# A graph-network kernel: where a stage of copied rows is computed, and the order and slots of its last gather stage

**Trace summary.** One profiled execution on the slowest core, in us unless ns is written; L12 is line 12 of the kernel. 1 busy time (PEld: TensorE's weight loads), 2 busy tenths in 40 slices (PEclk: granted clock), 3 DMA queues, 4 the chain that ended last, 5 costly groups with the idle time before them and its releaser, 6 DMA issues.

```text
span 2638.5 us, 30999 instructions
## 1 busy us (share of the span) xinstructions
PE 1917.3 (73%) x7398; PEld 1222.4 (46%) x7398; DVE 1735.4 (66%) x6542; ACT 1085.1 (41%) x3008; POOL 1377.2 (52%) x1388
## 2 busy tenths in 40 slices
PE   3989999839953442676788669999946556559993
PEld 2988888827731111565454334444411111125552
DVE  5544444467769765998788758888834444458773
ACT  0222222217633333454455536666633333324332
POOL 4777777700025775000777516666655444407776
PEclk9566566655556576555788979999965555556555
DMA  4555555453334553344688643333337766623441
GB/s 154 153 163 160 155 158 152 143 202 133 121 117 113 149 158 95 116 147 149 208 259 259 225 117 114 109 114 107 99 115 232 236 210 199 208 91 100 118 140 45
DMA packets 255479, 398.63 MB, mean 151 GB/s; under 512 B 80999, under 2 KB 97536, under 8 KB 255172
## 3 DMA queue, kind: packets, MB, share of 16 engines
q1 hardware_dynamic: 204340, 307.86, 36.5%
q0 software_dynamic: 43904, 75.95, 10.8%
q10 hardware_dynamic: 7056, 12.85, 1.3%
HBM read 225.25 MB, written 178.97 MB: 153 GB/s over the span
## 4 chain that ended last, share of the span: by engine, by line
DVE 20%; ACT 12%; issue 12%; DMA 7%; POOL 6%; PE 2%; SPq 0%; POOLq 0%; ACTq 0%; DVEq 0%
DMA out_dram<-xT 6%; POOL out_dram L661 5%; ACT outr L717 4%; DVE stats L671 3%; DVE msg L1898 3%; DVE big L1851 2%; DVE G L1145 2%; ACT big L1790 2%; ACT xT L1327 2%; DVE z L1637 2%; ACT msg L1671 2%; DVE mv L680 1%; DVE z L1500 1%; DVE z L1867 1%; DVE z L1645 1%
## 5 line engine op out<-in xcount | busy, mean ns | idle before, releaser
L655 POOL DMA_INDIRECT ring<-in_x_dram,idx x392 | 377.8, 964 | 147.4 <-issue 118.3
L717 ACT ACTIVATE outr<-z,rn 128x128 f32<-128x128 f32 x784 | 322.6, 483 | 302.3 <-DMA out_dram<-outr,idx 107.0
L655 POOL DMA_INDIRECT ring<-x_t,idx x280 | 268.8, 960 | 337.9 <-SPq L299 208.9
L655 POOL DMA_INDIRECT ring<-hidden_e,idx x196 | 192.0, 979 | 299.5 <-DVE idx L1358 242.2
L661 POOL DMA_INDIRECT x_t<-outr,idx x196 | 234.3, 1195 | 217.2 <-ACT outr L717 170.9
L1928 PE MATMUL bank<-DB,z 20*128 20x512 f32 x196 | 202.4, 1134 | 150.8 <-ACT z L1941 150.8
L1145 DVE TENSOR_TENSOR_SCAN G<-cont,G,bank 64x512 f32<-64x512 uint8 (+1 forms) x192 | 240.6, 1253 | 40.4 <-PE bank L1208 33.8
L661 POOL DMA_INDIRECT out_dram<-outr,idx x196 | 194.9, 994 | 119.5 <-ACT outr L717 61.3
L1208 PE MATMUL bank<-ident,msg 128*64 128x128 f32 (+1 forms) x588 | 154.1, 417 | 69.7 <-DVE msg L1130 66.8
L1017 DVE BATCH_NORM_STATS2 stats<-ring 128x6 f32<-128x128 f32 x196 | 42.7, 281 | 244.9 <-DMA ring<-in_x_dram,idx 244.9
L1298 PE MATMUL bank<-table,hT 128*128 128x391 bf16 x196 | 92.6, 473 | 152.9 <-DVE hT L1342 152.9
(11 more groups left out here) (384 smaller groups left out, 4441.5 us busy)
## 6 DMA issues: line engine op xcount, KB each, us to landing
hT<-in_x_dram SPq DMA_DIRECT2D x194, 256.0 KB
x_t<-outr SPq DMA_DIRECT2D x98, 256.0 KB, 2.4
x_e<-outr SPq DMA_DIRECT2D x98, 256.0 KB, 2.0
xload<-x_e SPq DMA_DIRECT2D x98, 256.0 KB, 2.8
x_t<-xload SPq DMA_DIRECT2D x48, 512.0 KB, 3.5
out_dram<-xT SPq DMA_DIRECT2D x73, 256.0 KB
xsrc_e<-ring SPq DMA_DIRECT2D x49, 256.0 KB, 2.6
xd_e<-ring ACTq DMA_DIRECT2D x49, 256.0 KB, 2.9
```

The costliest lines, as they stand in the source:

```text
L655: nc.gpsimd.indirect_dma_start(to(c), None, table, bass.IndirectOffsetOnAxis(ap=idx[:, kind, (g + 1) * GT + c:(g + 1) * GT + c + 1].bitcas ...
L717: ins = nc.scalar.activation(to[:, k, :], frm[:, k, :], ACT.Identity, bias=sc[:, k, 1:2], scale=sc[:, k, 0:1])
```

**Starting point.**

- time, median of 3: 2639.61 us (2635.01 to 2651.67)
- the profiled execution's own time: 2640.3 us
- its span: 2638.5 us
- PE busy, share of the span: 1917.3 us, 73%
- DVE busy: 1735.4 us, 66%
- ACT busy: 1085.1 us, 41%
- POOL busy: 1377.2 us, 52%
- mean granted clock of TensorE, share of full speed: 0.668
- DMA, mean over the span: 151 GB/s

**Computes.**

```python
# N=50000 nodes, E=25000 edges (src, dst; sorted by dst), F=128 features
x = _layernorm(x + gat2(x))        # layer 0: two attention layers
x = _layernorm(x + mean_gather(x @ W.T)[...] + b)         # layer 1
x = _layernorm(x + edge_mlp_mean_max_sum(x, edge_attr))   # layer 2
x = _layernorm(x + gat(x))         # layer 3: attention, one head
```

**Change tried.**

1. g on DVE: the dots of a group come before the sums of its quads.
2. g has eight output slots in place of four (the new ones are the row buffers `outr`, unused in g).
3. g on SP: quads are stored three behind the current one, ahead of the wait for the group's gather (before: two behind, after it).
4. g loads edge rows into four slots (`ring[:, :, 1]`) in place of two.
5. The rows of the isolated sources are made in d instead of e, with the same instructions, into `xT` in place of `msg`.

```diff
+        OQ = 8
+        go = oq + [outr[:, n] for n in range(RING)]
+        x3load = ring[:, :, 1]
...
+        sx = xTf[:, 0:2 * GE].rearrange("p (s e) -> p s e", s=2)
+
+        def local_tensor(pe):
...
+            def local(i, j):
+                g = RING * i + j
+                s = g % 2
+                wait(pe, f"s_ld{g % 4}", 16 * (g // 4 + 1))
+                need(pe, "s_ecT", g + 1)
+                need(pe, "s_row", g - 1)
+                nc.tensor.matmul(bank[5 + s][:], ident[:], dqf[:, g % 4, :], start=True, stop=False)
+                nc.tensor.matmul(bank[5 + s][:], hcT[g % 4], DB[0:GT * CN, :, :].rearrange("p t f -> p (t f)"),
+                                 start=False, stop=True).then_inc(S("s_mm"), 1)
+            return factors, local
...
+            def local(i, j):
+                g = RING * i + j
+                need(a, "s_mm", g + 1)
+                if g >= 2:
+                    wait(a, f"s_out{g % 2}", 16 * (g // 2))
+                for k in range(GT):
+                    ins = nc.scalar.activation(sx[:, g % 2, k * F:(k + 1) * F], bank[5 + g % 2][:, k * F:(k + 1) * F],
+                                               ACT.Copy, scale=alpha3[:, GT * g + k:GT * g + k + 1])
+                ins.then_inc(S("s_row"), 1)
+            return factors, local
...
-            pipeline(pe, [(0, turning(pe, tag, width)), (1, project)])
+            if tag == "d":
+                factors, local = local_tensor(pe)
+                pipeline(pe, [(0, turning(pe, tag, width)), (0, factors), (1, project), (1, local)])
+            else:
+                pipeline(pe, [(0, turning(pe, tag, width)), (1, project)])
...
-            groups(a, step)
+            if tag == "d":
+                factors, local = local_scalar(a)
+                pipeline(a, [(-1, factors), (1, local), (0, step)])
+            else:
+                groups(a, step)
...
-            pipeline(pe, [(0, turn), (0, factors), (1, project), (1, local)])
...
+            pipeline(pe, [(0, turn), (1, project)])
...
-            pipeline(a, [(-1, factors), (1, local), (0, step)])
+            groups(a, step)
...
             def summed(q):
-                node_sum(v, q, oq[(q - QC) % 4], bank[2 + q % 4])
+                node_sum(v, q, go[q % OQ], bank[2 + q % 4])
             for g in range(NG):
+                step(g)
                 for q in turns(g):
-                    if q - 1 >= QC:
+                    if q >= 1:
                         summed(q - 1)
-                step(g)
...
-                if k >= 4:
-                    a.wait_ge(S(f"go_out{k % 4}"), 32 * (k // 4))
-                node_rows(a, q, dqf[:, k % DQ, :], oq[k % 4])
+                if k >= OQ:
+                    a.wait_ge(S(f"go_out{k % OQ}"), 32 * (k // OQ))
+                node_rows(a, q, dqf[:, k % DQ, :], go[k % OQ])
...
-            for q in range(QC, QC + 4):
-                node_load(q)
-            load(0)
-            load(1)
+            for g in range(RING):
+                load(g)
+                node_load(g)
             for g in range(NG):
                 for q in turns(g):
                     if q + 4 < NQD:
                         node_load(q + 4)
+                    if q >= 3:
+                        node_store(q - 3)
+                if g and g + 3 < NG:
+                    load(g + 3)
                 if g < NG - NR:
                     gathered(sp, "g", g, GT * 16)
                     sp.dma_start(edge_row(xs_e, g), ringf[:, g % RING, 0, :]).then_inc(S(f"g_out{g % RING}"), 16)
-                if g + 2 < NG:
-                    load(g + 2)
-                for q in turns(g):
-                    if q - 2 >= QC:
-                        node_store(q - 2)
...
-            linear_sync(sp, "d", xd_e, x1_e, False, "_z")
-            barrier(sp)
-            linear_sync(sp, "e", x1_e, x2_e, False, "_z", also=e_local_sync(sp))
+            linear_sync(sp, "d", xd_e, x1_e, False, "_z", also=local_sync(sp))
             for s in range(2):
                 sp.wait_ge(S(f"s_out{s}"), 16 * len(range(s, NG, 2)))
+            barrier(sp)
+            linear_sync(sp, "e", x1_e, x2_e, False, "_z")
```

More of the change, by code:

```diff
@@ L1482, in c_sync, with factors, local_scalar, local_sync @@
                 wait(sp, f"c_out{j}", 16 * (BODIES + (j == 0)))
+        sx = xTf[:, 0:2 * GE].rearrange("p (s e) -> p s e", s=2)
+        def local_tensor(pe):
+            def factors(i, j):
+                g = RING * i + j
+                need(pe, "s_ecT", g - 1)
+                nc.tensor.transpose(bank[4 + 3 * (g % 2)][0:GT * CN, 0:P], ecov[:, four(g), :].rearrange("p t k -> p (t k)"),
+                                    ident[:]).then_inc(S("s_tr"), 1)
+            def local(i, j):
[8 more added lines that the diff above has]
+            return factors, local
+        def local_scalar(a):
+            def factors(i, j):
+                g = RING * i + j
+                need(a, "s_tr", g + 1)
+                need(a, "s_mm", g - 3)
+                nc.scalar.activation(hcT[g % 4], bank[4 + 3 * (g % 2)][0:GT * CN, 0:P], ACT.Copy).then_inc(S("s_ecT"), 1)
+            def local(i, j):
+                g = RING * i + j
+                need(a, "s_mm", g + 1)
[6 more added lines that the diff above has]
+            return factors, local
+        def local_sync(sp):
+            def load(i, j):
+                g = RING * i + j
+                need(sp, "s_mm", g - 3)
+                sp.dma_start(dqf[:, g % 4, :], edge_row(xsrc_e, g)).then_inc(S(f"s_ld{g % 4}"), 16)
+            def store(i, j):
+                g = RING * i + j
+                need(sp, "s_row", g + 1)
+                sp.dma_start(edge_row(x3s_e, g), sx[:, g % 2, :]).then_inc(S(f"s_out{g % 2}"), 16)
+            return (0, load), (3, store)
         def attend_vector(v, tag, frm, width, rev):
@@ L1891, in step @@
             def step(g):
-                j, s = g % RING, g % 2
-                wait(v, f"g_ld{s}", 16 * (g // 2 + 1))
+                j = g % RING
+                v.wait_ge(S(f"gx{j}"), 16 * (g // RING + 1))
                 gathered(v, "g", g, GT * 16)
@@ L1896, in step @@
                     for k in range(GT):
-                        frm = g_rows(g)[:, k, :] if n else xload[:, s, k, :]
+                        frm = g_rows(g)[:, k, :] if n else x3load[:, j, k, :]
                         c.do(v.tensor_tensor_reduce(msg[:, n, k, :], frm, attb[:, n, :], 1.0, 0.0, ALU.mult, ALU.add,
@@ L1942, in g_scalar @@
                 a.wait_ge(S(f"dq{k % DQ}"), 32 * (k // DQ + 1 + len(range(k % DQ, NQD, DQ))))
-                if k >= 4:
-                    a.wait_ge(S(f"go_out{k % 4}"), 32 * (k // 4))
-                node_rows(a, q, dqf[:, k % DQ, :], oq[k % 4])
+                if k >= OQ:
+                    a.wait_ge(S(f"go_out{k % OQ}"), 32 * (k // OQ))
+                node_rows(a, q, dqf[:, k % DQ, :], go[k % OQ])
         def g_sync(sp):
             def load(g):
-                s = g % 2
-                need(sp, "g_dot", g - 1)
-                sp.dma_start(xloadf[:, s, :], edge_row(x3_e, g)).then_inc(S(f"g_ld{s}"), 16)
+                need(sp, "g_dot", g - 3)
+                sp.dma_start(x3load[:, g % RING].rearrange("p t f -> p (t f)"), edge_row(x3_e, g)) \
+                    .then_inc(S(f"gx{g % RING}"), 16)
             def node_load(q):
@@ L1959, in node_store @@
                 need(sp, "o_row", q + 1)
-                quad_store(sp, q, oq[(q - QC) % 4], S(f"go_out{(q - QC) % 4}"))
-            for q in range(QC, QC + 4):
-                node_load(q)
-            load(0)
-            load(1)
+                quad_store(sp, q, go[q % OQ], S(f"go_out{q % OQ}"))
+            for g in range(RING):
+                load(g)
+                node_load(g)
             for g in range(NG):
@@ L1971, in g_sync @@
                     sp.dma_start(edge_row(xs_e, g), ringf[:, g % RING, 0, :]).then_inc(S(f"g_out{g % RING}"), 16)
-                if g + 2 < NG:
-                    load(g + 2)
-                for q in turns(g):
-                    if q - 2 >= QC:
-                        node_store(q - 2)
-            node_store(NQD - 2)
-            node_store(NQD - 1)
+            for q in range(NQD - 3, NQD):
+                node_store(q)
             for j in range(RING):
                 wait(sp, f"g_out{j}", 16 * len(range(j, NG - NR, RING)))
-            for s in range(4):
-                sp.wait_ge(S(f"go_out{s}"), 32 * len(range(s, NQD - QC, 4)))
+            for s in range(OQ):
+                sp.wait_ge(S(f"go_out{s}"), 32 * len(range(s, NQD, OQ)))
         block = ctx.enter_context(nc.Block())
```

**Outcome.** Faster: a run takes 4.5% less time than it did.

| | before | after |
|---|---|---|
| time, median of 10 | 2652.61 us | 2531.79 us (2516.92 to 2557.86) |
| ratio after to before | | 0.9553, 95% interval 0.952 to 0.9587 |
| span of the profiled execution | 2638.5 us | 2551.4 us |
| d, first edge-row store to e's first gather | 169.8 us | 217.7 us |
| e, first gather to f's first scatter | 319.4 us | 311.1 us |

The kernel is 4.5% faster. The ratios leave out slow runs, those over 1.5% above the fastest of the same kernel; the medians hold all runs. The stage rows are read from the starts of the first and last gathers, scatters and stores in the two traces. They account for the difference of the spans: +47.9 - 8.3 - 0.1 - 128.5 is -89.0 us; the rest, from the start to d and within h, is +1.9 us. The g row includes the end of f and the softmax ahead of h.

The account below looks back on a forecast made before the run. It took POOL's gathers and DMA transfers to bound the last gathers, POOL layer 1's stage, and DVE, with PE's added work, the attention stage. The terms -75 - 10 + 45 = -40 us gave 2600 us, range 2555 to 2650.

Parts of the forecast that it names:

- the wait for an output slot: Last gathers (g): ACT stands still 232.1 us until a stored output frees one of four slots; eight slots and earlier stores remove it.
- 6.2 us a group and 75 us in all: Last gathers (g): a group goes from 7.7 us to 6.2 us, minus 75 us for the stage.
- the 246 GB/s that another stage showed: Last gathers (g): layer 1's stage (e) ran at 246 GB/s against 213 here, which would give 6.7 us a group.
- The prediction's own first bound: Last gathers (g): POOL's gathers at 1.23 us each, 4.9 us a group, are left once ACT's wait is gone.
- plus 45 us: Attention stage (d): the local work moved in makes a group take 4.5 us instead of 3.5 to 3.7 us.
- PE's added work and the clock: Attention stage (d): PE gets 2.4 us more, needing 5.2 us a group, less what a clock above 0.50 gives back.
- The guess of an even 4.5 us a group: Attention stage (d): the time taken for each group after the move, giving plus 45 us.
- The danger that the prediction named: Attention stage (d): the clock stays at 0.50, a group takes over 6 us, plus 120 us; with g gaining only 50, about 2700 us.
- minus 10 us: Layer 1's stage (e): local work leaves ACT and PE; ACT's 5.1 us a group gives way to POOL's 4.9 us.
- Minus 75, minus 10, plus 45: Whole kernel: the terms for the last gathers, layer 1's stage and the attention stage, summing to -40 us, 2600 us.

**Why the prediction was wrong.**

**The main cause, which the prediction did not have whole.** The last gather stage went from 428.9 to 300.4 us because one ring of waits was cut: the dots of a group, the load of edge rows that waits for them, the output stores queued behind that load on SP, 3.24 us to land, ACT's rows in the freed slots, the sum, the next dots. It took 7.76 us and held one group. In the kernel before, moving the load behind the stores, nothing else, took 107.6 us off the stage; eight output slots alone, dots first alone and four load slots alone took 128.3, 125.9 and 129.1 us off. In the new kernel, four output slots, sums first or late stores put back one at a time left it at 298.8 to 300.6 us. So the edits do not add up: each of these four is enough or nearly enough by itself, and in the new kernel each of the three that was taken out again was not missed. The prediction blamed the wait for an output slot, 232.1 us on ACT. That wait is a part of the ring, and eight slots do cut it, but it was one of four places to cut.

**The step that failed: the size of that gain.** The prediction took 6.2 us a group and 75 us in all. It held the DMA engines to little more than the 246 GB/s that another stage showed, reasoning that they are never always busy; by that rate alone a group would take 6.7 us, and even with all engines always busy it reckoned 5.2 us. The stage came to 5.05 us a group and 128.5 us. The engines moved 334 GB/s on average over 220 us of it at a busy share of 0.98, and up to 375 GB/s in a stretch of 20 us. The 246 GB/s was no ceiling: in layer 1's stage the gathers came every 1.27 us ((1494.6 - 1246.8) / 195), which is POOL's own pace, so the engines carried no more because no more was asked. The kernel before had itself shown what they can carry, in a stretch of plain transfers of 512 KB each (window from 560 to 580 us: the last two numbers are the DMA share and GB/s):

```profile
560.00:580.00 20.00, 0.82 (x4) 0.73 (x4) 18.30 (x31) 1.06 (x1) 0.00 (x0) 0.50 0.95 375
```

The prediction's own first bound, 4.9 us a group from POOL's 1.23 us for each gather, was the right one, 0.15 us low.

**What sets that stage now.** POOL does: it issues a gather every 1.26 us, with 0.3 us between two and 2.1 us of waiting for dots in all. DVE now waits for gathered rows (57.9 + 42.0 us). DMA is nearly full too, so a busy share alone would not tell the two apart. The first gather stage does. There the gathers of the kernel before start from 31.9 to 528.0 us, 496.1 / 391 = 1.27 us each, with DMA busy 0.52 of the time from 100 to 500 us, and between them POOL waits for next to nothing but "issue" (the 28.2 us for DVE's indices lie ahead of the first):

```profile
L655 POOL DMA_INDIRECT ring<-in_x_dram,idx x392 | 377.8, 964 | 147.4 <-issue 118.3 <-DVE idx L565 28.2 <-DVE stats L1021 0.9
```

The pace is the same with DMA half idle. The Trainium skill, Perfetto Trace Analysis, section "DMA Instruction — SWDGE (GPSIMD)", states that the profiler's end of such an instruction is when its descriptors have been written, not when the data has moved; the trace agrees: the gather that POOL began at 2102.87 us has a row of 0.95 us, and the chain shows 5.21 us of DMA from its start before DVE could go on.

```profile
2102.56 0.30 issue
2102.87 5.21 DMA ring<-x_t,idx
```

**The cost in the attention stage (d): right in size for the profiled run, and that size is luck.** The prediction gave plus 45 us, and the trace has plus 47.9 us (169.8 to 217.7). Its mechanism was PE's added work and the clock. For 56 us PE was busy 56.00 us at 1.2 GHz, and a group took 6.6 us (DVE starts the same addition for two groups in turn at 1104.42 and 1111.04 us). Then the clock went to 2.4 GHz and a group took 3.8 us (1235.89 to 1251.08 us, four groups) against 3.53 before. The guess of an even 4.5 us a group is near the average over both phases, 217.7 / 49 = 4.4 us. The danger that the prediction named, a clock that stays low with over 6 us a group, is what three of the four profiled kernels with this stage have for a part of it.

**What it missed there: that this is a lottery.** In four profiled kernels with the same instructions in this stage it took 184.2, 207.7, 217.7 and 231.0 us. The clock stood at 1.2 GHz for about 3, 54, 76 and 107 us of it (summed from windows of 1 us), so each such microsecond cost some 0.46 us, an estimate from the differences of these four. With the clock high nearly throughout, the stage was still 14 us longer than before. In the shortest the clock was at 2.4 GHz from about 1073 us, in the new kernel from about 1138 us. In the longest it rose at about 1144 us, fell when PE had paused, and stayed low for some 40 us with PE busy (that kernel's windows: busy us of PE, its weight loads, DVE, ACT and POOL, then the granted clock, the DMA share and GB/s):

```profile
1180.00:1182.00 2.00, 0.80 (x4) 0.60 (x3) 1.97 (x7) 1.36 (x6) 0.00 (x0) 0.80 0.88 242
1182.00:1222.00 40.00, 40.00 (x103) 20.59 (x102) 21.39 (x77) 17.60 (x60) 0.00 (x0) 0.50 0.54 171
```

Taking the stage off the spans (2516.7, 2543.1, 2551.4 and 2564.9 us) leaves 2332.5, 2335.4, 2333.7 and 2333.9 us. So the spread of these kernels is how long the clock stays low in this stage. The profiled run of the new kernel, 2553.14 us, lies 21 us above the median of its timed runs. The Trainium skill, TensorE: Matmul & The Clock Gate, section "What's actually happening", has the clock throttled by default and released by PE's activity. The rise fits; the 56 us and the 40 us at 1.2 GHz with PE, by the profile, fully busy do not, and the measurement decides.

**Layer 1's stage (e): near in size, not in mechanism.** The prediction gave minus 10 us: ACT's loop had set 5.1 us a group, and POOL's gathers at 4.9 us come next. The profiled runs differ by 8.3 us, but the gathers hardly changed: first to last they took 247.8 us before and 246.3 us after, 1.27 and 1.26 us each. POOL set that pace already: it waited 7.6 us in all for PE and otherwise for nothing that the profile shows. 6.8 of the 8.3 us came behind the last gather, where the last groups drain. The granted clock fell from 0.86 to 0.60 without the local matmuls, and the gathers kept their pace.

The clock does matter while the local matmuls are in the stage, and the prediction did not price this. Six profiled kernels have them there, with the same instructions. In two the stage took 319.4 and 318.6 us, at a granted clock of 0.86 and 0.96; in four it took 337.0 to 339.0 us, at 0.72 to 0.75. Without them it took 311.0 to 311.5 us in four kernels. So the move gives back 7 to 8 us or some 26 to 28, by the clock that the stage would have had. The kernel before was profiled in one of its short runs: of 14 timed runs taken beside the experiments five took 2634.6 to 2641.1 us and nine 2654.0 to 2661.9 us, at a lower mean clock. That the nine are those with the long stage fits, but they have no profile.

**The sum.** Minus 75, minus 10, plus 45 became minus 128.5, minus 8.3, plus 47.9 in the profiled run. The last two were near, but each is one draw: the attention stage costs 14 to 61 us, and layer 1's stage gives back 7 to 28. With the local rows back in layer 1's stage the kernel took 2519.68 us against 2531.79 us, so that part of the change brought no gain that can be seen and probably costs some 12 us; the intervals of the ratios to the kernel before (0.9437 to 0.9556 and 0.952 to 0.9587) overlap, so this stays open. The forecast was 40 us off the kernel's time and the profiled runs differ by 87.1 us: the 53.5 us that the last gathers gave beyond their 75 are that miss, and more. The medians differ by still more, 120.8 us; the varying lengths of the other two stages can account for that, but no profile of a long run of the kernel before shows it.

**What to carry to other kernels.**

When no engine and no DMA is full, follow the chain through one period until it meets itself, and count how many groups lie between its ends: here a ring that held one group was worth its whole excess over the next limit, and any single slack in it freed all or most of that. Look at what stands behind a waiting instruction in an in-order queue; here a load that nobody needed yet held up stores that everybody needed, and swapping them was most of the gain. Take the next limit from an instruction's own pace in a stage where it runs freely, and do not take the bandwidth of a stage with another limit for a ceiling. Where the granted clock differs between runs of one kernel, compare a stage over several profiled kernels before pricing what is moved into it or out of it.

**What the hardware did that was not expected.**

- PE fully busy (56.00 of 56 us) with matmuls of 512 columns among others stayed at 1.2 GHz. In another run the clock fell when PE was busy 0.80 of 2 us, and then stayed at 1.2 GHz for 40 us with PE busy 40.00 of 40. In a third the same instructions had 2.4 GHz from near the stage's start, for about 130 us. What decides it was not found.
- The DMA engines kept a busy share of 0.93 to 1.03 for 220 us, at 304 to 375 GB/s in stretches of 20 us; indexed gathers ran at the same 1.26 us each meanwhile. In the kernel before a stretch of plain transfers (560 to 580 us) had reached 375 GB/s as well; its stages with indexed gathers showed at most 267 in such stretches.
